# Seven dense groups moved from the first stage to behind the last, and late rows loaded into the row buffer

### What is the reference?

```python
def _L0(x):                       # message, sum by destination, update
    messages = concat([x[src], x[dst]]) @ W_msg + b_msg
    agg = segment_sum(messages, dst, num_segments=n)
    return concat([x, agg]) @ W_upd + b_upd

def _L1(x):                       # attention over the edges and a self loop
    h = (x @ W.T).reshape(n, H, HD)
    alpha = leaky_relu(a_src[src] + a_dst[dst], 0.2)
    e = segment_softmax(alpha, dst)
    return segment_sum(h[src] * (e + 1), dst).reshape(n, -1)

x = layernorm(x + _L0(x))
x = layernorm(x + _L1(x))
```

### What does the change do?

The first stage gets 17 dense groups instead of 24; the numbers of all later groups go down by seven, and the seven last groups ("post") are worked on after the last step of stage D. The partitions that are scattered early become 108 of 128 from step 0, 112 from step 13, 118 from step 27 (before: 110 from step 0, 120 from step 28). The late rows grow from 2688 to 2816, from 21 to 22 scatters. They are loaded into the first columns of the row buffer, once those have been scattered, instead of the dense groups' buffers; GpSimd waits for the last stores of the dense groups itself.

```diff
-EARLY_FROM = ((0, 110), (28, 120))
-LATE_N = 2688
+EARLY_FROM = ((0, 108), (13, 112), (27, 118))
+LATE_N = 2816
-    A_N, B_N, G_N, S_N = 24, 19, 2, 5
+    A_N, B_N, G_N, S_N = 17, 19, 2, 5
-    D_DENSE = NG - D0
+    D_DENSE = 48
+    POST_N = NG - D0 - D_DENSE
+        post = [group(D0 + D_DENSE + m) for m in range(POST_N)]
...
@@ SyncE, the queue of loads and stores
                 sp.wait_ge(late_saved, 16 * NV)
-                for k in range(4):
-                    sp.wait_ge(out_stored[k], 16 * (NG // 4))
-                for k in range(LS):
-                    w = min(4, LT - 4 * k) * D
-                    sp.dma_start(late_buf(k)[0:LP, 0:w], late_tiles[:, 4 * k * D:4 * k * D + w]).then_inc(late_loaded, 16)
+                sp.wait_ge(first_steps_scattered, 16 * ST * LATE_STEPS)
+                for k in range(LATE_STEPS):
+                    a, b = ST * k, min(ST * k + ST, LT)
+                    sp.dma_start(rows[0:LP, a:b, 0:D], late_tiles[:, a:b, :]).then_inc(late_loaded, 16)
             over_d_steps(step_d)
             store_sums(NV - 1)
-            store_out(d_prior(NV - 1))
+            store_out(prior(post[0]))
+            load_x(ahead(post[0]))
             for v in range(NV - 4, NV):
                 store_late(v)
+            load_x(ahead(post[1]))
+            store_out(post[0])
+            for g in post[2:]:
+                if ahead(g) is not None:
+                    load_x(ahead(g))
+                store_out(prior(g))
+            store_out(post[-1])
             load_late()
...
@@ GpSimd
             pool.wait_ge(late_idx_loaded, 16)
-            for k in range(LS):
-                pool.wait_ge(late_loaded, 16 * LS)
-                for i in range(4 * k, min(4 * k + 4, LT)):
-                    pool.indirect_dma_start(out[:, :], bass.IndirectOffsetOnAxis(ap=late_i[0:LP, i:i + 1], axis=0),
-                                            late_buf(k)[0:LP, (i % 4) * D:(i % 4 + 1) * D], None, bounds_check=last_node,
-                                            oob_is_err=False).then_inc(late_scattered, 16)
+            for k in range(4):
+                pool.wait_ge(out_stored[k], 16 * (NG // 4))
+            pool.wait_ge(late_loaded, 16 * LATE_STEPS)
+            for i in range(LT):
+                pool.indirect_dma_start(out[:, :], bass.IndirectOffsetOnAxis(ap=late_i[0:LP, i:i + 1], axis=0),
+                                        rows[0:LP, i, 0:D], None, bounds_check=last_node,
+                                        oob_is_err=False).then_inc(late_scattered, 16)
...
@@ TensorE, after the last step of D and its carry
+            transpose_x(post[0])
+            for g in post[1:]:
+                transpose_x(g)
+                make_yz(prior(g))
+            make_yz(post[-1])
@@ ScalarE, after finish(NV - 1)
+            for g in post:
+                dense_stats(g)
@@ VectorE, after scales(batch(NV - 1))
+            keep_xt(post[0])
+            for g in post[1:]:
+                keep_xt(g)
+                finish_dense(prior(g))
+            finish_dense(post[-1])
             first_weights()
```

More of the change, by code:

```diff
@@ L71, in build @@
     D0 = S0 + S_N
-    D_DENSE = NG - D0
-    assert D_DENSE < NV
+    D_DENSE = 48
+    POST_N = NG - D0 - D_DENSE
+    assert D_DENSE < NV and POST_N == 7
     assert D == P and T == NV * ST and N == FULL * GROUP + TAIL * J and NG == 4 * NV
@@ L79, in build @@
     LT = LATE_N // LP
-    LS = -(-LT // 4)
+    LATE_STEPS = -(-LT // ST)
     late_parts, at = [], 0
@@ L84, in build @@
         at += (P - early) * (v1 - v0) * ST
-    assert at == LATE_N == LT * LP and LS <= 8
+    assert at == LATE_N == LT * LP
     EDGES_LAST = E - (P - 1) * T
@@ L252, in build @@
         late_saved, late_loaded, late_scattered = sem("late_saved"), sem("late_loaded"), sem("late_scattered")
+        first_steps_scattered = sem("first_steps_scattered")
         due_made, h_loaded, first_h_landed, tail_carried = (sem("due_made"), sems("h_loaded", 4), sem("first_h_landed"),
@@ L406, in late_of @@
             return table[first:first + (P - early) * w, :].rearrange("(q t) d -> q (t d)", t=w)
-        def late_buf(k):
-            return x_in[:, k, :] if k < 4 else out_st[:, k - 4, :]
         def step_cols(table, v):
@@ L652, in step_d @@
                     store_late(v - 4)
-            late_tiles = late_rows.rearrange("(p i) d -> p (i d)", i=LT)
+            late_tiles = late_rows.rearrange("(p i) d -> p i d", i=LT)
             def load_late():
                 sp.wait_ge(late_saved, 16 * NV)
-                for k in range(4):
-                    sp.wait_ge(out_stored[k], 16 * (NG // 4))
-                for k in range(LS):
-                    w = min(4, LT - 4 * k) * D
-                    sp.dma_start(late_buf(k)[0:LP, 0:w], late_tiles[:, 4 * k * D:4 * k * D + w]).then_inc(late_loaded, 16)
+                sp.wait_ge(first_steps_scattered, 16 * ST * LATE_STEPS)
+                for k in range(LATE_STEPS):
+                    a, b = ST * k, min(ST * k + ST, LT)
+                    sp.dma_start(rows[0:LP, a:b, 0:D], late_tiles[:, a:b, :]).then_inc(late_loaded, 16)
             over_d_steps(step_d)
             store_sums(NV - 1)
-            store_out(d_prior(NV - 1))
+            store_out(prior(post[0]))
+            load_x(ahead(post[0]))
             for v in range(NV - 4, NV):
                 store_late(v)
+            load_x(ahead(post[1]))
[5 more added lines that the diff above has]
+            store_out(post[-1])
             load_late()
@@ L784, in _ @@
                                             rows[0:early, t, 0:D], None, bounds_check=last_node, oob_is_err=False
-                                            ).then_inc(out_scattered, 16)
+                                            ).then_inc(first_steps_scattered if v < LATE_STEPS else out_scattered, 16)
             pool.wait_ge(late_idx_loaded, 16)
-            for k in range(LS):
-                pool.wait_ge(late_loaded, 16 * LS)
-                for i in range(4 * k, min(4 * k + 4, LT)):
-                    pool.indirect_dma_start(out[:, :], bass.IndirectOffsetOnAxis(ap=late_i[0:LP, i:i + 1], axis=0),
-                                            late_buf(k)[0:LP, (i % 4) * D:(i % 4 + 1) * D], None, bounds_check=last_node,
-                                            oob_is_err=False).then_inc(late_scattered, 16)
+            for k in range(4):
[5 more added lines that the diff above has]
+                                        oob_is_err=False).then_inc(late_scattered, 16)
             pool.wait_ge(first_fin, 1)
@@ L797, in _ @@
                                     bounds_check=last_node, oob_is_err=False).then_inc(first_scattered, 16)
-            pool.wait_ge(out_scattered, 16 * T)
+            pool.wait_ge(out_scattered, 16 * (T - ST * LATE_STEPS))
             pool.wait_ge(late_scattered, 16 * LT)
```

### What did one profiled run look like?

The page is one execution under the profiler, slowest core; times in us unless marked ns, Lnnn a source line. Parts: engine busy times, 40 slices in busy tenths (PEclk is TensorE's granted clock), DMA queues, the critical chain, the costliest instruction groups (busy, mean ns, idle before and its releaser), DMA issues.

```text
span 1588.3 us, 24692 instructions
## 1 busy us (share of the span) xinstructions
PE 1139.9 (72%) x6615; PEld 896.2 (56%) x6666; DVE 958.9 (60%) x3619; ACT 814.2 (51%) x3392; POOL 796.3 (50%) x830
## 2 busy tenths in 40 slices
PE   1777888887787878861167777877777898878860
PEld 1767777777777777750055665655654454544430
DVE  5346666667777777840055565555578677766660
ACT  0334454454566666640055665665686566646650
POOL 4655555554666566347733323324302556565566
PEclk9989999999999999985578988888897989989975
DMA  2345555444666666641145555545464777767741
GB/s 63 88 119 143 139 153 145 139 137 125 204 195 205 197 210 204 188 145 27 24 120 152 165 152 154 163 151 163 142 198 149 232 228 233 235 201 223 220 132 50
DMA packets 191332, 250.64 MB, mean 158 GB/s; under 512 B 29424, under 2 KB 100087, under 8 KB 191195
## 3 DMA queue, kind: packets, MB, share of 16 engines
q1 hardware_dynamic: 163515, 209.96, 42.1%
q0 software_dynamic: 27680, 39.11, 10.7%
HBM read 144.16 MB, written 117.78 MB: 165 GB/s over the span
## 4 chain that ended last, share of the span: by engine, by line
PE 27%; DVE 21%; issue 18%; ACT 16%; another core or an unknown queue 15%; POOL 3%; DMA 0%; SPq 0%; DVEq 0%; ACTq 0%; POOLq 0%
PE bank L856 9%; ACT squares L1092 7%; PE bank L842 3%; ACT squares_e L1092 3%; DVE x_t L1411 3%; ACT rows L1246 2%; DVE delta L1572 2%; DVE out_st L1432 2%; ACT root_z L1107 2%; PE bank L864 2%; DVE rows L1445 2%; PE bank L881 2%; DVE bank L1500 2%; DVE s_z L1427 1%
## 5 line engine op out<-in xcount | busy, mean ns | idle before, releaser
L856 PE MATMUL bank<-w_yz,x_t 128*128 128x256 f32 x1568 | 448.3, 418 | 82.9 <-DVE x_t L1411 32.6
L1092 ACT ACTIVATE squares<-bank 128x256 bf16<-128x256 f32 (+1 forms) x784 | 291.6, 379 | 283.0 <-remote 144.0
L856 PEld LDWEIGHTS bank<-w_yz,x_t 128*128 128x128 f32 x1568 | 296.3, 210 | 151.1 <-issue 58.9
L748 POOL DMA_INDIRECT rows<-h_rows,q_i x196 | 196.1, 1001 | 289.2 <-DVE q_i L1514 198.6
L783 POOL DMA_INDIRECT out<-rows,dst_inner x196 | 197.3, 1007 | 142.1 <-ACT rows L1246 75.6
L705 POOL DMA_INDIRECT ring<-in_x,src_i x196 | 186.3, 950 | 147.1 <-PE bank L864 83.3
L705 POOL DMA_INDIRECT ring<-in_x,heads_all x196 | 188.9, 964 | 130.0 <-PE bank L864 83.2
L842 PE MATMUL bank<-ident,x_in 128*128 128x128 f32 (+1 forms) x784 | 127.6, 288 | 173.3 <-DVE x_t L1411 123.9
L1427 DVE RECIPROCAL s_z<-root_z 128x2 f32<-128x2 f32 x382 | 62.3, 163 | 314.0 <-issue 170.8
L842 PEld LDWEIGHTS bank<-ident,x_in 128*128 128x128 f32 (+1 forms) x784 | 96.2, 149 | 223.4 <-issue 219.5
L1432 DVE TENSOR_TENSOR out_st<-bank,s_z 128x256 f32<-128x256 f32 x382 | 162.2, 425 | 13.2
(11 more groups left out here) (310 smaller groups left out, 2207.4 us busy)
## 6 DMA issues: line engine op xcount, KB each, us to landing
x_in<-in_x SPq DMA_DIRECT2D x195, 256.0 KB
out<-out_st SPq DMA_DIRECT2D x195, 256.0 KB
src_rows<-delta SPq DMA_DIRECT2D x49, 264.0 KB
rows<-src_rows SPq DMA_DIRECT2D x49, 264.0 KB
h_rows<-delta SPq DMA_DIRECT2D x49, 264.0 KB
node_rows<-node SPq DMA_DIRECT2D x49, 256.0 KB
ring<-node_rows SPq DMA_DIRECT2D x49, 256.0 KB
sum_rows<-rows SPq DMA_DIRECT2D x49, 256.0 KB
```

The lines of the kernel that those rows point to most:

```text
L748: pool.indirect_dma_start(rows[:, t, :], None, h_rows.rearrange("p (t c) -> (p t) c", c=HA), bass.IndirectOffsetOnAxis(ap=q_i[:, t:t + 1], ...
L856: pe.matmul(bank[0:parts, b, j * 256:j * 256 + 256], x_t[:, k % 2, r:r + parts], w_yz[:, :], start=j == 0, stop=True, skip_group_check=True)
L1092: return nc.scalar.activation(squares_to, in_, ACT.Square, scale=float(D) ** -0.5, accum_out=out1)
```

### How long did it take before?

| what | value |
|---|---|
| time, median of 3 runs | 1227.23 us (1226.22 to 1227.34) |
| span of the profiled execution | 1588.3 us |
| TensorE, matmuls busy | 1139.9 us, 72% |
| VectorE / ScalarE / GpSimd busy | 958.9 / 814.2 / 796.3 us |
| a stretch of stage A, 200 to 300 us: TensorE busy, granted clock | 82.16 of 100 us, 1.00 |
| a stretch of stage D, 1400 to 1500 us: TensorE busy, granted clock | 81.56 of 100 us, 0.90 |
| the end, 1530 to 1560 us: TensorE busy, granted clock | 6.56 of 30 us, 0.63 |
| the end, 1560 to 1589 us: TensorE busy, GpSimd busy | 0 of 29 us, 18.60 us |
| mean of one: root of a half group, reciprocal, scaling of a half group | 296, 163, 425 ns |

### What was predicted before the run?

Stage A was taken as bound by TensorE at the full granted clock, the end by GpSimd's scatters. 20.6 us saved less about 15.5 given back made a gain of about 5 us: 1222 us, between 1213 and 1232 us.

### Did it help?

Slower: a run takes 4.6% more time than it did.

| | kernel before | changed kernel |
|---|---|---|
| median of 5 runs | 1227.34 us (1226.22 to 1228.65) | 1283.59 us (1282.24 to 1286.24) |
| ratio, 95% interval | | 1.0459 (1.0446 to 1.0472) |
| span of the profiled execution | 1588.3 us | 1280.5 us |

The change costs 56 us. The profiled execution of the kernel before was disturbed: its span is 361 us over the median. Profiling alone does not do this, as the changed kernel's profiled span of 1280.5 us shows.

What follows compares the result with a forecast made beforehand.

Steps and rivals of the forecast that it cites:

- The step that failed: Behind stage D's last finish: GpSimd, still busy with early scatters, leaves some 14 us free for the post groups.
- its waits: In stage D: the new waits on dense groups should cost nothing at the end.
- The step on stage A: In stage A: a dense group costs about 2.95 us, so seven fewer save about 20.6 us, all on the path.
- The step on the end: Behind stage D: post groups of 3.1 us, store and reload start late scatters about 14 us later; one more adds 1.3 us.
- The counter-case: Post groups: TensorE stays at low clock, 4.3 us each, late scatters some 23 us later, about 1231 us; slower: chance 0.20.

### Why was the prediction wrong?

**The main cause.** The loss comes from the number 118. An early scatter writes one column's finished rows of the low partitions to their nodes, and 88 of them, of 118 partitions, took GpSimd 1.64 us each, against 0.94 us for 112 and 0.99 us for 108. The old kernel with nothing but the new list of partitions took 1305.13 us, 77 us more than the kernel before; the changed kernel with 117 in place of 118 (from step 29 instead of 27, with one late scatter more) took 1230.7 us, 53 us less than as it was given. The duration follows the largest divisor up to 16 of the number of partitions: 118 = 2 x 59 has 2, its neighbour 117 = 9 x 13 has 13 and takes 0.99 us, 116 has 4 and takes 1.26 us, the prime 113 takes 2.36 us.

The Trainium skill, page DMA: Bandwidth & Descriptors, section Why a DMA increments its semaphore by 16 and not by 1, says that a DMA is spread over the largest number of engines up to 16 that divides the outer dimensions of both sides. The durations here, in the order of that divisor from 0.94 us at 16 to 2.36 us at 1, fit this; over how many engines a scatter went is in no row that was read.

**How it becomes the end.** In the changed kernel's stage D, scatters of 112 partitions kept up with the finishes (10.7 us for two steps, eight scatters of 1.24 us each with their issue). With 118 a step's four scatters need 4 x 1.94 = 7.8 us against 5.4 us, so GpSimd falls behind by 2.4 us in each of the 22 steps, and it has pauses on top, in which the trace shows nothing that it waits for: 25 us in five. With 117 in place of 118 there was one such pause, of 4.35 us. So it ended its early scatters 91 us behind the last finish of stage D, where with 117 it was 17 us. The 88 scatters took 196 us from first to last; at 0.99 and 0.30 us each they would have taken 114. Of the 82 us between, 88 x 0.65 = 57 us are the longer scatters, and the rest is about what the pauses took.

**The step that failed.** The prediction took the delay of GpSimd behind the last finish, "some 14 us behind the last finish are free for the post groups" (the dense groups moved behind the last stage), over from the trace before. It priced the moved groups, the reload and one more late scatter, and said of the new list only that its waits should cost nothing at the end. The waits did cost nothing: GpSimd went into the 118s without idle time. But the length of the list's scatters has no term in the sum: a scatter was taken to cost the same whatever its number of partitions. In its place the runs showed 0.65 us more for each of the 88 scatters of 118, and the pauses. The trace before could not show otherwise, as its scatters had only 110, 120 and 128 partitions, and all of them took about 1.0 us. In GpSimd's timeline of the kernel before, at the change from 110 to 120:

```profile
1414.78 0.99 POOL L783 DMA_INDIRECT out<-rows,dst_inner  x1 [0.31 <-issue]
...
1421.69 1.00 POOL L783 DMA_INDIRECT out<-rows,dst_inner  x1 [0.30 <-issue]
```

Of the 61.6 us between the forecast of 1222 us and the measured 1283.59 us, 53 are gone with 117 in place of 118; the other 8.7 us belong to the end of the kernel.

**The step on stage A was right.** 20.6 us were forecast for seven groups less; with 117 in place of 118 in both the old and the new order of work, the last step of stage A came 20.8 us sooner and the last finish of stage D 19.1 us.

**The step on the end was mis-sized.** The prediction let the late scatters start about 14 us later than before. Its own terms (post groups from 1541.5 us, seven of 3.1 us, and 4 us for the last store and the reload) give 1567.2 us, 10.9 us later; the 14 come from the upper part of the range that it gave for the end of the groups. A post group was estimated at 3.1 us and took 3.29 us. But the first late scatter, with 117 in place of 118, started 33.4 us behind the end of the last finish (1190.13 against 1156.75 us) where the old order had 15.4 us: 18.0 us later. The last store and the six reloads behind it took longer than the 4 us that the prediction gave them: GpSimd got on 8.7 us after the store's issue at 1181.46 us. So the late scatters started 1.1 us earlier than in the old order, where 6.6 us (20.6 less 14) were forecast for the move without the longer list. The profiled run lost these 1.1 us again by some 4 us at its very end, which no row explains, and by the medians the kernel with the groups moved took 2.65 us more. Both kernels of that comparison had 23 late scatters.

**The counter-case.** The prediction's way to the other side was that TensorE stays at the low clock for all seven post groups, 4.3 us each, which made 1231 us. The low clock did come, but only at the first group: in the changed kernel as given, TensorE had been idle for 4.46 us, the granted clock was 0.50 from 1154.5 to 1159.5 us, the 1.2 GHz level, and a half's product took 1.91 us; from 1160 us on it took 1.1 us, at a granted clock of 0.98, the level of 2.4 GHz. With 117, where the post groups set the end, it cost 1.3 us and not the 8 that were feared. That this kernel took 1230.7 us, close to the counter-case's 1231, is a coincidence.

### What carries over to other kernels?

The number of partitions of an indirect scatter is not only an amount of work: by these runs it should have a large divisor up to 16. Writing 117 for 118 was worth 53 us here. When a diff changes several constants, price each by itself, above all those for which the trace before has no row. And work moved behind the last stage is free only as far as something else takes that long anyway: GpSimd needed 15.4 us from the last finish to the late scatters in any case, but the post groups took 24.7 us to their last store and the store and the reload 8.7 us more, so 18 of the 19 us came back. Putting the reload ahead of the last stores was not tried. As an estimate it could give back some 5 us at most: the late scatters also have to wait until the last dense groups are stored, and that store, issued at 1181.46 us, had landed at some 1184.4 us if it took the 2.9 us that the kernel's dense stores took in the median.

### What did the runs show of the hardware?

- One indirect scatter on GpSimd took 0.94 us for 112 partitions, 0.99 us for 108 and 117, 1.08 us for 119, 1.12 us for 114, 1.17 us for 115, 1.26 us for 116, 1.64 us for 118 and 2.36 us for 113, with rows of 512 bytes each. An estimate from these times: they grow by about 13 ns for each partition in the quotient of the number and its largest divisor up to 16 (7 for 112, 59 for 118, 113 for 113: 0.94, 1.64 and 2.36 us).
- With the list of 118 the software queue moved 36,608 packets, in the old order of work and in the new one; with the list of 117 it was 28,064 in both.
- Runs of early scatters have pauses of some 3 to 9 us in which the trace shows nothing that GpSimd waits for: five among the 88 scatters of 118 partitions, 17 scatters apart, in the old order of work and in the new one, and one among all early scatters with the list of 117. What they are stays open.
